# A feed-forward layer in fp32 by column blocks, four batches on row groups, and two T chunks ahead of S

### What does this kernel compute?

```python
h = cond(x, cond_8)                  # per batch: the weights of one of 8 experts, silu(up) * gate, then down
x = x + attn(h)                      # 16 heads of 8 channels, two-sided ALiBi, softmax over 256 keys
def cond2(x, w):                     # a base matrix, and 8 low-rank pairs weighted by cond_8
    out = einsum('btc,oc->bto', x, W_base) + b_base
    return out + 2.0 * einsum('bter,eor,be->bto', einsum('btc,erc->bter', x, As), Bs, w)
def ffn(x):                          # 128 -> 32 -> 512 -> 32 -> 128
    P = einsum('bsd,dr->bsr', x, U1)
    H = gelu(einsum('bsr,rf->bsf', P, V1) + b1)
    Q = einsum('bsf,fr->bsr', H, U2)
    return einsum('bsr,rd->bsd', Q, V2) + b2
x = x + ffn(cond2(x, cond_8))
```

### What does the change do?

The feed-forward layer is computed in fp32 without splits and stacks. P stays on its 32-row groups. For each half of the batches (q) and each block of 128 hidden columns (f), `ff_up` makes, for each pair of batches (p), two products of 32 rows, 128 weight columns and 256 positions, on two row groups into two banks; one gelu takes both. `ff_rank` adds up the four blocks in one bank, with four batches on four column groups. `ff_down` works on row groups again, in pairs of batches, and four sums and stores of 512 columns end the kernel. VectorE rather than ScalarE takes O and OnT of the last batch. The last T chunk goes to another bank, and the first two `ff_up` go ahead of `low_rank(6)`. Apart from that, the first two T chunks of batch 0 go ahead of the next S chunk. The diff leaves out declarations, the removed split of V1 and the like.

```diff
@@ -135,19 +133,15 @@
...
-        H = [[wexp[NF * p + f][:, 0:512] for f in range(NF)] for p in range(2)]
-        Q4 = [sb(f"Q4{j}", [128, 512]) for j in range(2)]
-        Y = [sb(f"Y{j}", [128, 512]) for j in range(2)]
...
+        P = sb("P", [128, 512])
+        idle = sb("idle", [128, 512], bf16)
+
+        H = [[wexp[2 * f + p][:, 0:512] for p in range(2)] for f in range(NF)]
+        Q = [sb(f"Q{q}", [128, SEQ]) for q in range(2)]
+        Y = [[sb(f"Y{q}{p}", [128, 512]) for p in range(2)] for q in range(2)]
+
+        banks = ctx.enter_context(nc.psum_tensor("banks", [128, 8, 512], fp32))
+        bank = [banks[:, n, :] for n in range(8)]
...
-        def ff_ps(n):
-
-            return last_ps[(CH + n) % 3]
+        def t_bank(i, n):
+
+            if i < B - 1 or n < 2:
+                return T_ps[n % 2]
+            return M_ps[1] if n == CH - 1 else last_ps[n % 3]
...
@@ -308,18 +303,17 @@
                 if later < B:
                     load_q(later, whole, qk_in[later % SETS])
 
-            view = out_d.rearrange("p (q j s) -> p q j s", q=2, j=4)
-            for u, (j, c0, c1) in enumerate(UNITS):
-                sp.wait_ge(y_taken, u + 1)
-                sp.dma_start(view[:, c0 // SEQ:c1 // SEQ, j, :],
-                             Y[u % 2][:, 0:c1 - c0].rearrange("p (q s) -> p q s", s=SEQ)).then_inc(out_done[u % 2], 16)
-            for p in range(2):
-                sp.wait_ge(out_done[p], 16 * len(UNITS[p::2]))
+            for q in range(2):
+                for p in range(2):
+                    sp.wait_ge(y_taken, 2 * q + p + 1)
+                    c0 = (4 * q + 2 * p) * SEQ
+                    sp.dma_start(out_d[:, c0:c0 + 2 * SEQ], Y[q][p][:, :]).then_inc(out_done, 16)
+            sp.wait_ge(out_done, 4 * 16)
 
         @block.gpsimd
...
@@ -352,24 +346,11 @@
...
-                pool.tensor_copy(v1_parts[:, 0, :], F("v1")).then_inc(v1_done, 1)
-                pool.wait_ge(v1_done, 1)
-                pool.tensor_tensor(v1_rest[:, :], F("v1"), v1_parts[:, 0, :], ALU.subtract).then_inc(v1_done, 1)
-                pool.wait_ge(v1_done, 2)
-                pool.tensor_copy(v1_parts[:, 1, :], v1_rest[:, :]).then_inc(v1_done, 1)
-                pool.wait_ge(v1_done, 3)
-                pool.tensor_tensor(v1_parts[:, 2, :], v1_rest[:, :], v1_parts[:, 1, :], ALU.subtract)\
-                    .then_inc(v1_done, 1)
-
             for b in range(B):
                 remainder(b, b % 2)
                 low_part(b, b % 2)
...
 
             for b in range(2, B):
...
@@ -488,28 +469,19 @@
 
             act.wait_ge(pb_done, 1)
             nc.scalar.activation(warm[:, :], pbias[:, :], ACT.Gelu_apprx_tanh)
-            take_o(B - 1)
-
-            def late_q(u):
-                j, c0, c1 = UNITS[u]
-                act.wait_ge(q_done, u + 1)
-                act.wait_ge(y_done, u - 1)
-                nc.scalar.activation(Q4[u % 2][:, 0:c1 - c0], O_ps[u % 2][:, 0:c1 - c0], ACT.Copy)\
-                    .then_inc(q_taken[u % 2], 1)
-
-            for u, (j, c0, c1) in enumerate(UNITS):
+
+            for q in range(2):
                 for f in range(NF):
-                    n = NF * u + f
-                    act.wait_ge(h_done, n + 1)
-                    if u >= 2:
-                        act.wait_ge(q_done, u - 1)
-                    nc.scalar.activation(H[u % 2][f][:, 0:c1 - c0], ff_ps(n)[:, 0:c1 - c0], ACT.Gelu_apprx_tanh,
-                                         bias=F("b1")[:, f:f + 1]).then_inc(gelu_done, 1)
-                    if (u, f) == (1, 0):
-                        take_ont(7)
-                    if (u, f) == (4, 1):
-                        late_q(3)
-            late_q(4)
+                    for p in range(2):
+                        act.wait_ge(h_done, 2 * (NF * q + f) + p + 1)
+                        if q >= 1:
+                            act.wait_ge(q_done, f + 1)
+                        nc.scalar.activation(H[f][p][:, :].rearrange("p (j s) -> p j s", s=SEQ),
+                                             banks[:, 2 * p:2 * p + 2, 0:SEQ], ACT.Gelu_apprx_tanh,
+                                             bias=F("b1")[:, f:f + 1]).then_inc(gelu_done, 1)
+
+            act.wait_ge(q_done, 2 * NF)
+            nc.scalar.activation(Q[1][:, :], O_ps[1][:, 0:SEQ], ACT.Copy).then_inc(q_taken, 1)
 
         @block.vector
...
                                         A("bv").rearrange("p (a c) -> p a c", a=1).broadcast_to([128, NB, BLK]),
                                         ALU.add).then_inc(v_taken, 1)
-
-            def stack_v1():
-
-                dve.wait_ge(v1_done, 4)
-                dve.wait_ge(zero_done, 3)
-                nc.vector.tensor_copy(v1_first[0:96, :], v1_parts[0:96, 0, :])
-                nc.vector.tensor_copy(v1_first[96:128, :], v1_parts[96:128, 1, :])
...
@@ -640,71 +603,49 @@
                     if i == 0 and n == 4:
                         weigh_lora()
 
-            def split_p(rows, cols, n, products):
+            def take_p(src, rows, c0, products):
 
                 dve.wait_ge(p_done, products)
-                nc.vector.tensor_scalar(Pparts[rows, 0, cols], S_ps[0][rows, cols], pbias[rows, 0:1], None, ALU.add)\
-                    .then_inc(p_split, 1)
-                dve.wait_ge(p_split, 4 * n + 1)
-                nc.vector.scalar_tensor_tensor(out=Prest[rows, cols], in0=S_ps[0][rows, cols],
-                                               scalar=pbias[rows, 0:1], in1=Pparts[rows, 0, cols],
-                                               op0=ALU.add, op1=ALU.subtract).then_inc(p_split, 1)
-                dve.wait_ge(p_split, 4 * n + 2)
-                nc.vector.tensor_copy(Pparts[rows, 1, cols], Prest[rows, cols]).then_inc(p_split, 1)
-                dve.wait_ge(p_split, 4 * n + 3)
-                nc.vector.tensor_tensor(Pparts[rows, 2, cols], Prest[rows, cols], Pparts[rows, 1, cols], ALU.subtract)\
-                    .then_inc(p_split, 1)
-
-            def stack_p(u, splits):
-
-                j, c0, c1 = UNITS[u]
-                dve.wait_ge(p_split, 4 * splits)
-                for s, part in enumerate((0, 1, 2, 0)):
-                    last = nc.vector.tensor_copy(Pstack[j][32 * s:32 * s + 32, c0:c1],
-                                                 Pparts[32 * j:32 * j + 32, part, c0:c1])
-                last.then_inc(stack_done, 1)
-
-            def take_q(u):
-                j, c0, c1 = UNITS[u]
-                dve.wait_ge(q_done, u + 1)
-                if u >= 2:
-                    dve.wait_ge(y_done, u - 1)
-                nc.vector.tensor_copy(Q4[u % 2][:, 0:c1 - c0], O_ps[u % 2][:, 0:c1 - c0])\
-                    .then_inc(q_taken[u % 2], 1)
-
-            def finish(u):
-                j, c0, c1 = UNITS[u]
-                dve.wait_ge(y_done, u + 1)
-                if u >= 2:
-                    dve.wait_ge(out_done[u % 2], 16 * (u // 2))
+                nc.vector.tensor_scalar(P[rows, c0:c0 + SEQ], src[rows, 0:SEQ], pbias[rows, 0:1], None, ALU.add)\
+                    .then_inc(p_taken, 1)
+
+            def take_last_o():
+
+                dve.wait_ge(pv_done, pv_count(B - 1, 1))
+                for h in range(2):
+                    nc.vector.tensor_copy(OS[h][:, :], O_ps[h][:, 0:SEQ]).then_inc(o_taken[h], 1)
+
+            def take_last_ont():
+
+                dve.wait_ge(ont_done, B)
+                nc.vector.tensor_copy(OnT[:, :], M_ps[0][:, 0:SEQ]).then_inc(ont_taken, 1)
+
+            def finish(q, p):
+
+                dve.wait_ge(y_done, 2 * q + p + 1)
+                at = 6 if q == 0 else 2 * p
+                c0 = (4 * q + 2 * p) * SEQ
                 nc.vector.scalar_tensor_tensor(
-                    out=Y[u % 2][:, 0:c1 - c0].rearrange("p (q s) -> p q s", s=SEQ),
-                    in0=M_ps[1 - u % 2][:, 0:c1 - c0].rearrange("p (q s) -> p q s", s=SEQ), scalar=F("b2"),
-                    in1=x1[:, :].rearrange("p (q j s) -> p q j s", q=2, j=4)[:, c0 // SEQ:c1 // SEQ, j, :],
+                    out=Y[q][p][:, :].rearrange("p (j s) -> p j s", s=SEQ), in0=banks[:, at:at + 2, 0:SEQ],
+                    scalar=F("b2"), in1=x1[:, c0:c0 + 2 * SEQ].rearrange("p (j s) -> p j s", s=SEQ),
                     op0=ALU.add, op1=ALU.add).then_inc(y_taken, 1)
 
-
             residual(B - 3)
-            split_p(slice(0, 128), slice(0, SEQ), 0, 1)
+            take_p(S_ps[0], slice(0, 128), 0, 1)
+            take_p(S_ps[0][:, SEQ:2 * SEQ], slice(0, 64), SEQ, 1)
             normalise(6)
-            split_p(slice(0, 64), slice(SEQ, 2 * SEQ), 1, 1)
-            stack_p(0, 2)
-            stack_v1()
             residual(6)
-            stack_p(1, 2)
-            split_p(slice(64, 96), slice(SEQ, 2 * SEQ), 2, 2)
+            take_p(M_ps[0], slice(64, 96), SEQ, 2)
+            take_last_o()
             normalise(7)
-            stack_p(2, 2)
-            stack_p(3, 3)
+            take_last_ont()
             residual(7)
-            take_q(0)
```

(219 more changed lines are left out.)

### Where does the old version spend its time?

The page is one execution under the profiler, slowest core; times in us unless marked ns, Lnnn a source line. Parts: engine busy times, 40 slices in busy tenths (PEclk is TensorE's granted clock), DMA queues, the critical chain, the costliest instruction groups (busy, mean ns, idle before and its releaser), DMA issues.

```text
span 161.8 us, 6618 instructions
## 1 busy us (share of the span) xinstructions
PE 152.2 (94%) x2830; PEld 111.0 (69%) x2830; DVE 104.7 (65%) x261; ACT 96.5 (60%) x206; POOL 28.9 (18%) x49
## 2 busy tenths in 40 slices
PE   6989999999888999999999999999999998899991
PEld 2468788776758788788878878787887666443330
DVE  0064444578878676686777768678776359867641
ACT  3237777757575565485467548556654764696650
POOL 6002555532355901001001010010010000000000
PEclk9999999999999999999999999999999999999999
DMA  4889677897776652343335423432000000000033
GB/s 153 264 255 310 133 219 235 246 319 212 208 163 210 197 166 67 105 133 116 109 83 150 120 51 136 129 91 91 4 6 6 1 5 4 0 0 4 13 121 127
DMA packets 12272, 20.07 MB, mean 124 GB/s; under 512 B 1924, under 2 KB 9348, under 8 KB 11172
## 3 DMA queue, kind: packets, MB, share of 16 engines
q1 hardware_dynamic: 11956, 18.41, 38.7%
q10 hardware_dynamic: 288, 1.25, 2.6%
HBM read 15.33 MB, written 4.19 MB: 121 GB/s over the span
## 4 chain that ended last, share of the span: by engine, by line
PE 78%; DVE 7%; DMA 6%; ACT 2%; SPq 2%; issue 2%; POOL 1%
PE bank L794 19%; PE bank L847 13%; PE bank L785 10%; PE bank L718 5%; PE bank L955 4%; PE bank L739 4%; PE bank L729 4%; DMA QS<-mrows 3%; PE bank L884 3%; PE bank L968 3%; PE bank L977 2%; PE bank L758 2%; PE bank L872 2%; DMA wexp<-in_wexp_dram 2%; DVE mx L575 2%; PE bank L749 2%
## 5 line engine op out<-in xcount | busy, mean ns | idle before, releaser
L575 DVE TENSOR_REDUCE mx<-bank 128x2 f32<-128x384 f32 (+2 forms) x112 | 54.9, 532 | 21.6 <-PE bank L794 21.6
L459 ACT ACTIVATE PB<-bank 128x512 f32<-128x512 f32 x80 | 46.2, 603 | 36.0 <-PE bank L794 35.6
L785 PE MATMUL bank<-cb 128*64 128x256 bf16 (+1 forms) x320 | 42.2, 260 | 2.1 <-DVE mx L575 1.3
L794 PE MATMUL bank<-KS,QS 78*64 78x128 bf16 (+3 forms) x512 | 31.1, 233 | 0.0
L794 PE MATMUL bank<-QS,KS 80*64 80x128 bf16 (+3 forms) x512 | 30.8, 232 | 0.0
L785 PEld LDWEIGHTS bank<-cb 128*64 128x64 bf16 x320 | 17.9, 108 | 11.9 <-issue 7.1
L847 PE MATMUL bank<-PB,vaug 64*32 64x192 f32 (+3 forms) x1024 | 23.6, 301 | 0.2 <-ACT PB L459 0.2
L794 PEld LDWEIGHTS bank<-QS,KS 80*64 80x64 bf16 x512 | 21.9, 110 | 0.0
L794 PEld LDWEIGHTS bank<-KS,QS 78*64 78x64 bf16 x512 | 21.9, 110 | 0.0
L847 PEld LDWEIGHTS bank<-PB,vaug 64*32 64x32 f32 x1024 | 17.4, 106 | 5.7 <-issue 3.7
L527 DVE SCALAR_TENSOR_TENSOR silu_up<-bank,wexp,sig_up 128x256 f32<-128x256 f32 x16 | 7.0, 478 | 12.5 <-ACT sig_up L385 12.5
(11 more groups left out here) (86 smaller groups left out, 186.5 us busy)
## 6 DMA issues: line engine op xcount, KB each, us to landing
KS<-stage_qk SPq DMA_DIRECT2D x7, 576.0 KB
QS<-stage_qk SPq DMA_DIRECT2D x21, 192.0 KB
stage_qk<-parts SPq DMA_DIRECT2D x8, 384.0 KB, 6.2
wexp<-in_wexp_dram SPq DMA_DIRECT2D x7, 386.5 KB, 4.1
out_dram<-Y SPq DMA_DIRECT2D x3, 256.0 KB, 2.5
pf<-in_pf_dram ACTq DMA_DIRECT2D x1, 711.0 KB, 7.1
KS<-stage_qk SPq DMA_DIRECT2D x2, 288.0 KB
QS<-stage_qk SPq DMA_DIRECT2D x6, 96.0 KB
```

The lines of the kernel that those rows point to most:

```text
L459: nc.scalar.activation(PB[at % RING][:, :], src[:, :], ACT.Exp).then_inc(exp_done, 1)
L575: last = nc.vector.tensor_reduce(mx[i % 2][:, h, js.start:js.stop, blk], src[:, :, col:col + width], AX.X, ALU.max)
L785: nc.tensor.matmul(view[f * BLK:(f + 1) * BLK, :, d0:d1].rearrange("p j (w s) -> p j w s", w=wide), ident_b[:, f * BLK:(f + 1) * BLK], mas ...
L794: last = nc.tensor.matmul(view[f * BLK:(f + 1) * BLK, n, col:col + width], stationary[0:rows, head, blk * BLK:(blk + 1) * BLK], moving[0:r ...
```

### What were the times without the change?

| | |
|---|---|
| measured time | 166.21 us, median of 3 runs (165.53 to 168.74) |
| the profiled execution | 163.91 us; span 161.8 us, 6618 instructions |
| TensorE matmul busy | 152.2 us (94%), 2830 instructions |
| VectorE busy | 104.7 us (65%) |
| ScalarE busy | 96.5 us (60%) |
| GpSimd busy | 28.9 us (18%) |
| TensorE clock granted | full in all 40 slices |
| chain that ended last | TensorE 78%, VectorE 7%, DMA 6%, ScalarE 2% |

### What was predicted before the run?

From about 138 us on TensorE, the chain of waits through ff_up, ff_rank and ff_down sets the end. Terms -0.7 - 0.5 - 0.8 + 1.0 + 0.4 = -0.6 us, partly eaten by finer exchange: 165.5 us, range 162.0 to 168.8 us.

### What happened to the run time?

New time over old: 1.0212, so slower.

| | before | after |
|---|---|---|
| measured time, median of 6 runs | 165.87 us (164.59 to 168.74) | 168.84 us (168.00 to 170.05) |
| ratio | | 1.0212, 95% interval 1.0148 to 1.0275 |
| the profiled execution | 163.91 us, span 161.8 us | 168.0 us, span 165.9 us |
| mean clock granted in it | 1.00 | 0.977 |

All ratios to the kernel before leave out the runs more than 1.5% above the fastest of the same kernel, here the slowest of the kernel before and none of the changed kernel; over all runs the medians differ by 168.84 / 165.87 = 1.018. All six runs of the changed kernel have a mean clock between 0.953 and 0.985.

A forecast was written before the change was run, and what follows sets the result against it.

The forecast's parts named there:

- the term for the start of attention: Where attention sets in: the S chunk comes after TensorE's wait for the row maxima instead of before it, costing some 0.4 us.
- The way to slower that the prediction named: In ff_up: fp32 pairs run one after the other, adding some 5 us, about 170.5 us; slower by over 2% had chance 0.20.
- the wait of 0.49 us: Where attention sets in: TensorE was taken to wait 0.49 us for the rows of maxima.
- 0.7 us back at its start: Before the feed-forward end: batch 6's residual starts with its product and two ff_up pairs fill TensorE's wait, some 0.7 us back.
- 1.3 us from TensorE's work and ScalarE's waits: Feed-forward part: TensorE's work falls 0.5 us to 14.8 us; ScalarE loses the last attention copies, some 0.8 us of waits back.
- 1.0 us lost at the end: Kernel's end: two sums of 512 columns instead of one of 256 (0.48 us), about 1.0 us more.
- The pairs on row groups: In ff_up: 32 fp32 products of 256 columns run in pairs, estimated at 0.5 us a pair, 8.0 us together.
- the feared 0.85 us: In ff_up: time of each fp32 pair if its two products on row groups run one after the other.

### Why was the prediction wrong where attention sets in, and right at the end?

**The main cause.** The change is slower, 168.84 against 165.87 us, because its two T chunks (scores that need the row maxima) ahead of the S chunk (which doesn't) leave TensorE with nothing to do while the maxima come through the DMA, and after that empty wait the granted clock falls. In the trace TensorE was idle for 2.66 us, the clock then was 0.55 and 0.60 in the two windows from 52 to 60 us, and the stretch from the first T chunk to the first values product took 8.65 us in place of 5.14 us. With idle matmuls in that wait and everything else as changed, the clock stayed at 1.00 and the stretch took 5.72 us; on one chip this took the kernel from 167.72 to 165.84 us. It comes with the order: with S ahead of T and the new feed-forward part the kernel took 166.8 us (before on that chip: 167.1 us), with T ahead 169.42 us. A mean clock under 0.988, the line between traces with and without the fall, came in 17 of 18 runs of the changed kernel and in 7 of 16 of the new feed-forward part with the old order. Beside the old feed-forward part the new order's effect isn't clear (6 of 11 runs against 20 of 47 of the kernel before), so that the new part has a share in the fall, through a later landing of the maxima say, is not excluded.

The Trainium skill, "TensorE: Matmul & The Clock Gate", section "HAM oscillation — how this bites in real kernels", tells of a matmul loop whose waits for a DMA bring the array back to half rate, so that work after each wait starts slow. The trace agrees, with 0.55 of the clock after the wait. The waits of the loop there are some 3 to 5 us; here one of 2.66 us went before the fall.

**The step that failed** was the term for the start of attention: "the S chunk which ran before that wait now comes after it, costing some 0.4 us". The shift of the chunk was sized nearly right, 0.58 us at the full clock. What it left out is the clock, 8.65 - 5.72 = 2.93 us in the trace. It took TensorE's wait as free of charge beyond its length, and put no term for the clock, which the profile before shows at full in all slices. The way to slower that the prediction named, pairs of products that run one after the other, didn't come.

**A second error lay under it:** the wait of 0.49 us was read from one execution as if it were a property of the kernel. In nine profiled runs of these kernels the maxima landed between 49.3 and 53.5 us, and the profile before was the earliest of them. The kernel before has the low mean clock as well, in 20 of the 47 runs taken beside the experiments; on two chips together these have a median of 168.96 us, the other 27 one of 165.6 us. So the changed kernel's 168.84 us is about what the kernel before takes in its own runs with a low clock, and what the change did was to make them the rule. Part of the 4.1 us between the two traces, 1.49 us, is this landing and not shown to be the change's doing.

**The feed-forward end was forecast rightly in sum.** Forecast: 0.7 us back at its start, 1.3 us from TensorE's work and ScalarE's waits, 1.0 us lost at the end, or 1.0 us less. Measured from the last T chunk on: the last values product starts 1.65 us after it in place of 2.57 us (0.92 us back), from there to the end of the last ff_rank it takes 16.74 us in place of 18.09 us (1.35 us back), and from there to the end 5.44 us in place of 4.04 us (1.40 us lost): 0.87 us less. How the middle part divides between TensorE's work and ScalarE's waits was not measured. Taken alone, with the order of before, it made a ratio of 0.9975 (0.9912 to 1.0037), which is no measurable difference.

**The pairs on row groups** (two products of 32 rows at once) were estimated at 0.5 us, and that was close: in the trace the first 14 of the 16 pairs of `ff_up` took 6.80 us, counted from the start of each to the start of what follows, or 0.49 us a pair. (The 8.9 us of its row count each pair past the start of what follows, 0.70 us where that starts after 0.63 us.) They do run side by side, so the feared 0.85 us was not met: two neighbouring pairs, eight passes, took 0.64 us together. But a pair alone between products of other shapes took 0.63 us. A full-height product of the same 256 columns took 0.43 us in the chain. The Trainium skill, "TensorEngine Tiling (Array Packing)", section "Key Properties", says that a change of tiling mode drains TensorE; 0.63 against 0.43 us would fit it, but no run here took the alternation away, so that is argued and not shown.

**Left open:** the exact share of the landing in the difference between the first two medians, since clocks of single runs of the kernel before aren't known there; and which waits in the order of before suffice for a fall. In the trace of the new feed-forward part with the old order the waits were 1.17 and 1.35 us, with landing at 51.96 us, and the clock fell from 54 us on. Also open is why the changed kernel's maxima landed when they did.

### What carries over to other kernels?

Work that stands ahead of a wait for a DMA is worth more than its own time if it is all that TensorE has there: look at what the reordering leaves in the wait, and price the matmuls after it at the lower clock. Where the wait can't be avoided, some idle matmuls in it kept the clock here (no mean clock under 0.988 in 28 runs with filling, 17 in 18 of the changed kernel without), at the risk of holding up the next work when the data come early. Before a wait for a DMA goes into a sum as a number, read it from several runs, and compare mean clocks run by run before a slower median is laid to the change that was meant.

### What did the runs show of the hardware?

The length of the last wait alone didn't tell whether the clock would fall: it fell after 2.66, 2.39 and 2.12 us idle in three traces of the changed kernel, stayed after 1.76 us with the new order alone, and fell after 1.35 us, with 1.17 us of idle time shortly before, in the new feed-forward part with the old order. Once down, in the trace of the changed kernel it came back at about 59 us, though TensorE had been at work again since 50.84 us. The two transfers of the maxima (4 KB each), begun between 43.8 and 46.9 us, took from 5.55 to 7.00 us to land. In two traces of one kernel, the new feed-forward part with the old order, the clock stayed where they landed at 51.08 us, and fell where they landed at 51.96 us.
